# Macaron layer on one core: the first feed-forward's tiles are listed by batch, and batch 0's preparation for attention stands inside its loop

## What was changed

The tiles of feed-forward 1 are listed by batch of the first token that falls in them: for each expert the tiles that hold tokens of batch 0 come first (at most 23 tiles in all), then those that begin in batch 1, and so on. The shared expert of batches 2 and 3 is done in four pieces of 256 tokens at steps 3, 10, 17 and 24 of the loop. All six folds are in the loop. Batch 0's y rows are gathered and combined at steps 30 to 43, its rows are normalised and turned at steps 40 to 46, its first product with the folded weights is made at steps 47 and 48 and its first values at step 49. The one-hots are made by one operation each for every tile of tokens and choice (64 operations of 128 or 48 elements a partition) in place of six over many at once. The diff, cut to its core:

```diff
-    FOLD_STEPS = (12, 24, 36)
-    FOLD_LOADS = {8: 1, 16: 2, 28: 3, 40: 4}
-    LAST_FOLD_UNIT = 1
-    FOLD_PLACE = (0, 1, 0, 1, 0, 0)
+    FOLD_STEPS = (8, 15, 22, 29, 32, 36)
+    FOLD_LOADS = {8: 1, 10: 2, 17: 3, 24: 4, 30: 5}
+    FOLD_PLACE = (0, 1, 0, 1, 0, 1)
+    PIECE_STEPS = (3, 10, 17, 24)
+    PIECES = 2 * (B - EARLY_SHARED)
+    FIRST_TILES = TB * TOPK + E - 1
+    FIRST_GATHERS = {30: 0, 32: 1, 33: 2, 35: 3, 36: 4, 38: 5, 39: 6, 41: 7}
+    FIRST_COMBINES = {33: 0, 36: 1, 39: 2, 42: 3}
+    FIRST_SCALES = {37: 0, 43: 1}
+    FIRST_NORMS = {40: 0, 44: 1}
+    FIRST_TURNS = {41: 0, 45: 1}
+    FIRST_RSTD = 41
+    FIRST_G_STEPS = {47: 0, 48: 1}
+    FIRST_VALUES_STEP = 49
...
-                    pe.matmul(rank[:, NT, :], ones[:], half_tile[:], start=False, stop=False, skip_group_check=True)
+                    pe.matmul(rank[:, NT:, :], ones[:], half_tile[:].unsqueeze(1).to_broadcast([P, B, E]), start=False,
+                              stop=False, skip_group_check=True)
                 for t in range(t0, t1):
-                    m = pe.matmul(rank[:, t + 1:NT + 1, :], ones[:],
-                                  choice[:, t, :].unsqueeze(1).to_broadcast([P, NT - t, E]), start=False,
+                    end_at = RANKED - t // TB
+                    m = pe.matmul(rank[:, t + 1:end_at, :], ones[:],
+                                  choice[:, t, :].unsqueeze(1).to_broadcast([P, end_at - t - 1, E]), start=False,
                                   stop=(t == NT - 1), skip_group_check=True)
...
+            def piece_gu(p):
+                b, half = EARLY_SHARED + p // 2, p % 2
+                at = slice(half * PAIR, (half + 1) * PAIR)
+                if p == 0:
+                    pe.wait_ge(s_indexed, 1)
+                else:
+                    pe.wait_ge(s_fold_lo, p)
+                for side in range(2):
+                    lhs = [[(w_hi, w_lo)[part][:, E * WCOLS + k * GU + side * F:E * WCOLS + k * GU + (side + 1) * F]
+                            for part in range(2)] for k in range(KH)]
+                    rhs = [[front_x[0][b][:, part, k, at] for part in range(2)] for k in range(KH)]
+                    m = three_pass(bank[FRONT_BANK][:, side * PAIR:(side + 1) * PAIR], lhs, rhs)
+                m.then_inc(s_sg, 1)
+
+            def piece_y(p):
+                pe.wait_ge(s_slo, EARLY_SHARED + p + 1)
+                at = E * WCOLS + KH * GU
+                for q in range(2):
+                    m = three_pass(bank[FRONT_BANK][:, q * H:(q + 1) * H],
+                                   [[piece_hT[:, part, q * P:(q + 1) * P] for part in range(2)]],
+                                   [[w_hi[:, at:at + H], w_lo[:, at:at + H]]])
+                m.then_inc(s_sy, 1)
...
+                if s in PIECE_STEPS:
+                    piece_gu(PIECE_STEPS.index(s))
+                if s - 3 in PIECE_STEPS:
+                    piece_y(PIECE_STEPS.index(s - 3))
                 if s in FOLD_STEPS:
                     fold(next(folded))
+                if s in FIRST_TURNS:
+                    first_turn(FIRST_TURNS[s])
+                if s in FIRST_G_STEPS:
+                    first_g(FIRST_G_STEPS[s])
+                if s == FIRST_VALUES_STEP:
+                    attn_values(0, 0, 0, 0)
 
             ffn(0, between1)
 
-            shared_gu(0, 2)
-            shared_gu(0, 3)
-            fold(next(folded))
-            shared_y(0, 2)
-            shared_y(0, 3)
-            first_turn(0)
-            fold(next(folded))
-            first_g(0, 0)
-            first_turn(1)
-            first_g(1, 0)
-            first_g(0, 1)
-            first_g(1, 1)
...
+            def piece_silu(p):
+                act.wait_ge(s_sg, EARLY_SHARED + p + 1)
+                act.activation(piece_h, bank[FRONT_BANK][:, 0:PAIR], ACT.Silu).then_inc(s_ssilu, 1)
+
+            def piece_hi(p):
+                act.wait_ge(s_smul, EARLY_SHARED + p + 1)
+                act.wait_ge(s_sy, 2 * EARLY_SHARED + p)
+                act.copy(piece_hT[:, 0], bank[FRONT_BANK][:, PAIR:2 * PAIR]).then_inc(s_shi, 1)
...
+            def piece_mul(p):
+                up = bank[FRONT_BANK][:, PAIR:2 * PAIR]
+                dve.wait_ge(s_ssilu, EARLY_SHARED + p + 1)
+                dve.tensor_tensor(up, up, piece_h, ALU.mult).then_inc(s_smul, 1)
+
+            def piece_lo(p):
+                dve.wait_ge(s_shi, EARLY_SHARED + p + 1)
+                dve.tensor_tensor(piece_hT[:, 1], bank[FRONT_BANK][:, PAIR:2 * PAIR], piece_hT[:, 0].bitcast(F32),
+                                  ALU.subtract).then_inc(s_slo, 1)
+
+            def piece_sink(p):
+                t = EARLY_SHARED * TB + 2 * p
+                rows = x_sb[:, t:t + 2, :]
+                dve.wait_ge(s_sy, 2 * EARLY_SHARED + p + 1)
+                dve.wait_ge(s_row_norm, t + 2)
+                dve.scalar_tensor_tensor(out=rows, in0=bank[FRONT_BANK][:].rearrange("p (i h) -> p i h", i=2), scalar=0.5,
+                                         in1=rows, op0=ALU.mult, op1=ALU.add).then_inc(s_ssink, 1)
...
+            def list_tiles():
                 nonlocal routed
+                dve.wait_ge(s_xn_out, 16 * B)
+                dve.wait_ge(s_pair_t, FRONT_PAIRS)
+                dve.memset(class_cum[:, 0, :], ROUND).then_inc(s_route, 1)
+                dve.memset(seg_first[:, 0:1], 0.0).then_inc(s_route, 1)
+                routed += 2
+                dve.wait_ge(s_route, routed)
                 dve.wait_ge(s_rank, 2)
-                chained(dve.tensor_scalar(rounded[:, 1:], rank[:, NT, :], (P + 1) / 2.0, ROUND, ALU.max, ALU.add))
-                chained(dve.tensor_tensor_scan(ends[:], unrounds[r], rounded[:], 0.0, ALU.add, ALU.add))
-                chained(dve.tensor_tensor(where, rank[:, 0:NT, :], starts.unsqueeze(1).to_broadcast([P, NT, E]),
-                                          ALU.add))
-                chained(dve.tensor_tensor(work, picks[r], where.unsqueeze(1).to_broadcast([P, TOPK, NT, E]), ALU.mult))
+                cum = class_cum[:].rearrange("p c e -> p (c e)")
+                chained(dve.tensor_scalar(class_cum[:, 1:, :], rank[:, RANKED - 1:NT - 1:-1, :], (P + 1) / 2.0, ROUND,
+                                          ALU.max, ALU.add))
+                dve.tensor_tensor_scan(seg_first[:, 1:], cum[:, E:], cum[:, 0:LISTED], 0.0, ALU.add, ALU.subtract).then_inc(
+                    s_route, 1)
+                dve.tensor_scalar(class_start[:], class_cum[:, 0:B, :], -ROUND, None, ALU.add).then_inc(s_route, 1)
+                routed += 2
+                dve.wait_ge(s_route, routed)
+                dve.tensor_tensor(seg_back[:], class_start[:],
+                                  seg_first[:, 0:LISTED].rearrange("p (c e) -> p c e", e=E), ALU.subtract).then_inc(s_route, 1)
+                routed += 1
+                at, parts = 0, []
+                for c in range(1, B):
+                    n = NT - c * TB
+                    parts.append(beyond[:, at:at + n, :])
+                    at += n
+                    dve.tensor_tensor(parts[-1], rank[:, c * TB:NT, :], class_start[:, c:c + 1, :].to_broadcast([P, n, E]),
+                                      ALU.is_ge).then_inc(s_route, 1)
+                    routed += 1
+                dve.wait_ge(s_route, routed)
+                dve.tensor_tensor(seg_step[:], seg_back[:, 1:], seg_back[:, 0:B - 1], ALU.subtract).then_inc(s_route, 1)
+                dve.tensor_tensor(where, rank[:, 0:NT, :], seg_back[:, 0:1, :].to_broadcast([P, NT, E]),
+                                  ALU.subtract).then_inc(s_route, 1)
+                routed += 2
+                dve.wait_ge(s_route, routed)
+                for c in range(1, B):
+                    dve.tensor_tensor(parts[c - 1], parts[c - 1],
+                                      seg_step[:, c - 1:c, :].to_broadcast([P, NT - c * TB, E]), ALU.mult).then_inc(s_route, 1)
+                    routed += 1
+                dve.wait_ge(s_route, routed)
+                for c in range(1, B):
+                    chained(dve.tensor_tensor(where[:, c * TB:], where[:, c * TB:], parts[c - 1], ALU.subtract))
+
+            def slots():
+                nonlocal routed
+                chained(dve.tensor_tensor(work, picks[0], where.unsqueeze(1).to_broadcast([P, TOPK, NT, E]), ALU.mult))
...
-            def pick_tiles(r):
-                shape = [P, NT, TOPK, SLOT_TILES + 1]
-                if r == 0:
-                    dve.wait_ge(s_xn_out, 16 * B)
-                    dve.wait_ge(s_pair_t, FRONT_PAIRS)
-                else:
-                    dve.wait_ge(s_pair_t, 2 * FRONT_PAIRS - BATCH_PAIRS)
-                    dve.wait_ge(s_g, 2 * B * HEADS)
-                dve.tensor_tensor(pick_tile[:], tile_at[:].unsqueeze(1).unsqueeze(1).to_broadcast(shape),
-                                  tiles[r].rearrange("p k t -> p t k").unsqueeze(3).to_broadcast(shape),
-                                  ALU.is_equal).then_inc(s_tile_at, 1)
-
```

(178 more changed lines are left out.)

182 lines of the change are left out of this document (73 added, 109 removed).

## The program it belongs to

```python
def ffn(x):                                   # T = 2048, H = 256, F = 128, E = 16, K = 2
    scores = sigmoid(x @ gate_w)
    _, selected = top_k(scores + expert_bias, 2)
    w = take(scores, selected); w = w / (w.sum(-1) + 1e-20)
    comb = zeros((T, E)).at[arange(T)[:, None], selected].add(w)
    shared = silu(x @ shared_gate_w) * (x @ shared_up_w) @ shared_down_w
    for e in range(E):
        g, u = split(x @ experts_gate_up[e], 2)
        routed += comb[:, e:e+1] * (silu(g) * u @ experts_down[e])
    return shared + routed

def attn(x):                                  # per batch: 512 tokens, 3 heads of 256
    Q, K, V = x @ Wq[h].T, x @ Wk[h].T, x @ Wv[h].T
    w = softmax(Q @ K.T / sqrt(256), axis=2)
    return mean_h(w @ V) @ fc_w.T + fc_b

x = x + 0.5 * ffn(layernorm(x))
x = x + attn(layernorm(x))
x = x + 0.5 * ffn(layernorm(x))
```

## The kernel as it stood

| | before |
|---|---|
| median of 3 runs (lowest to highest) | 507.37 us (507.04 to 507.48) |
| span of the profiled execution | 536.1 us |
| TensorE busy | 452.1 us (84%) |
| VectorE busy | 341.1 us (64%) |
| GpSimd busy | 277.8 us (52%) |
| ScalarE busy | 264.5 us (49%) |
| mean granted TensorE clock | 0.949 |

### One profiled run, no edit

One profiled execution on the slowest core, in us unless ns is written; L12 is line 12 of the kernel. 1 busy time (PEld: TensorE's weight loads), 2 busy tenths in 40 slices (PEclk: granted clock), 3 DMA queues, 4 the chain that ended last, 5 costly groups with the idle time before them and its releaser, 6 DMA issues. The chain is left out here.

```text
span 536.1 us, 10128 instructions
## 1 busy us (share of the span) xinstructions
PE 452.1 (84%) x2951; PEld 398.7 (74%) x2951; DVE 341.1 (64%) x1053; ACT 264.5 (49%) x708; POOL 277.8 (52%) x322
## 2 busy tenths in 40 slices
PE   1676799999778899999999999989878579999872
PEld 1454688888658789989888888888767467888761
DVE  5489565555347575367557765775767657666658
ACT  3855266666423455445444453544345334666640
POOL 5368755554064653375336648477481552555560
PEclk9977799999987999999999999999999869999996
DMA  8762366566521100021101111013014453455857
GB/s 294 248 186 98 120 197 175 154 204 123 153 80 56 44 20 1 1 59 31 31 1 40 40 42 53 32 58 106 21 64 143 146 198 109 144 163 169 281 171 245
DMA packets 44468, 60.33 MB, mean 113 GB/s; under 512 B 6080, under 2 KB 36800, under 8 KB 44416
## 3 DMA queue, kind: packets, MB, share of 16 engines
q1 hardware_dynamic: 34688, 37.11, 21.9%
q0 software_dynamic: 7584, 20.98, 13.1%
q10 hardware_dynamic: 2144, 1.60, 0.9%
HBM read 34.75 MB, written 24.91 MB: 111 GB/s over the span
## 5 line engine op out<-in xcount | busy, mean ns | idle before, releaser
L2098 POOL TENSOR_TENSOR e_sp<-raw,e_sp 128x512 fp32r<-128x512 f32 x48 | 62.2, 1295 | 70.2 <-ACT e_sp L1164 69.6
L400 PE MATMUL bank<-v_sp,e_sp 128*128 128x256 f32 x576 | 77.2, 284 | 3.0 <-DVE x_sb L1703 2.0
L400 PEld LDWEIGHTS bank<-v_sp,e_sp 128*128 128x128 f32 x576 | 74.3, 191 | 6.7 <-issue 2.8
L400 PE MATMUL bank<-g_sp,xT 128*128 128x512 f32 x288 | 74.8, 395 | 0.1
L2024 POOL DMA_INDIRECT pair_dram<-raw,slot_i x47 | 45.9, 976 | 46.6 <-ACT raw L1055 30.4
L2062 POOL DMA_INDIRECT raw<-xn_dram,gather_at x47 | 45.5, 968 | 35.3 <-PE bank L406 21.2
L1187 ACT ACTIVATE raw<-bank,softmax_row 128x512 f32<-128x512 f32 x48 | 33.2, 691 | 55.2 <-DVE softmax_row L1853 54.8
L400 PEld LDWEIGHTS bank<-g_sp,xT 128*128 128x128 f32 x288 | 51.7, 189 | 9.4 <-issue 0.2
L400 PE MATMUL bank<-w_hi,e_sp 128*128 x188 | 52.3, 300 | 1.7 <-DVE e_sp L1672 0.7
L400 PE MATMUL bank<-w_hi,xt_late 128*128 x188 | 48.1, 318 | 4.7 <-DVE xt_late L1676 4.0
L1672 DVE TENSOR_TENSOR e_sp<-bank,e_sp 128x128 fp32r<-128x128 f32 x94 | 27.3, 290 | 37.5 <-ACT e_sp L1025 27.3
(11 more groups left out here) (287 smaller groups left out, 1107.7 us busy)
## 6 DMA issues: line engine op xcount, KB each, us to landing
stage<-slab_dram SPq DMA_DIRECT2D x47, 136.0 KB
y_dram<-stage SPq DMA_DIRECT2D x47, 128.0 KB
late_pair<-pair_dram SPq DMA_DIRECT2D x16, 256.0 KB, 3.8
slab_dram<-stage SPq DMA_DIRECT2D x17, 136.0 KB
stage<-in_w_pack SPq DMA_DIRECT2D x6, 384.0 KB, 4.4
stage_more<-in_w_pack SPq DMA_DIRECT2D x6, 384.0 KB, 3.1
x_sb<-in_x SPq DMA_DIRECT2D x4, 512.0 KB, 7.9
xn_dram<-xn_all SPq DMA_DIRECT2D x4, 512.0 KB, 5.0
```

The lines of the kernel that those rows point to most:

```text
L400: m = pe.matmul(dst, lhs[k][l], rhs[k][r], start=(first and k == 0 and i == 0), stop=(last and k == n - 1 and i == 2), skip_group_check=True)
L2098: pool.tensor_tensor(e_sp[:, i, 1, :], e32[:, i, :], e_sp[:, i, 0, :].bitcast(F32), ALU.subtract).then_inc(s_e_lo, 1)
```

## On the chip

The kernel now needs 0.91% more time.

| | before | with the change |
|---|---|---|
| median (lowest to highest), 11 runs each | 507.48 us (507.01 to 511.53) | 513.16 us (511.38 to 513.72) |
| ratio, 95% interval | | 1.0091, 1.0071 to 1.0111 |
| span of the profiled execution | 536.1 us | 512.1 us |
| TensorE busy | 452.1 us | 438.7 us |
| VectorE busy | 341.1 us | 352.0 us |

The kernel became slower by 0.9%, where 501.2 us was forecast. The profiled execution of before spans 536.1 us where its timed runs take 507, and it was longer in the stretch in question too, so the kernel before was profiled once more in the experiments (507.0 us), and differences are taken from that second profile.

A forecast was written before the change was run, and what follows sets the result against it. The loop and attention were taken as TensorE-bound. Moves -9, filled idle time -1, new waits +3 and routing +1 summed to -6, so 501.2 us, range 496 to 505.5; chance of faster 0.84.

The forecast's parts named there:

- Moving shared experts, folds and batch 0's preparation into the loop: First feed-forward's loop up to attention's first scores: 29.5 us go, 18.4 us of work move in, 2 us of drain stay; 9 us gained.
- filled idle time: Expert loop of the first feed-forward: filling some of its 8.5 idle TensorE us may give 1 us more.
- new waits: Expert loop: combines, statistics and normalisation stand between expert tiles in VectorE's order; 3 us of new TensorE waits.
- the late fold: Behind attention's first scores: one fold moves from there into the loop, 1.9 us gained.
- The stretch that goes: Between the first feed-forward's last expert matmul and attention's first scores (145.5 to 173.1 us): 27.6 us go.
- Listing: Routing, ahead of the one-hots: about 14 short operations added, some 2.3 us.
- The one-hots: Routing on VectorE: 64 short operations take 6.4 us, where six operations took 8.7 us.
- routing in all: Routing: TensorE no longer waits 3.3 us for the last long one-hot, but all listing precedes it; 1 us lost.
- The 0.1 us each: Routing on VectorE: estimated time of each of the 64 short one-hot operations.
- The strongest other way in the prediction: Short operations cost 0.2 us each (6.4 us more), loop stalls TensorE 8 us, not 3: 512.6 us; chance of slower 0.11.

## Afterwards

### Why the prediction was wrong

The main cause of the measured outcome, 513.16 us against 507.48, is the making of the one-hots by 64 short VectorE operations in place of six long ones: they cost more themselves, and they and the expert count ahead of them wait for GpSimd. The token table (gather_at), which releases the gathers of the tokens' rows, was ready at 60.7 us instead of 49.8, 10.9 us late. TensorE could not fill that time: from 34 to 62 us it waited 7.6 us for the one-hots and 4.9 us for the expert count, where before it waited 3.1 us for the one-hots. With the short operations alone put into the kernel before, the token table was 10.7 us late and the kernel took 519.41 us beside 508.16; with the long ones put back into the changed kernel it came 7.6 us earlier and the kernel took 506.09 us, against 508.16 for the kernel before.

*Moving shared experts, folds and batch 0's preparation into the loop was to gain 9 us, 1 more by filled idle time, less 3 by new waits: 7 us, of which 1.9 behind attention's first scores by the late fold, so 5.1 ahead of them.* Right in direction and nearly in size ahead of the scores: from the token table to the first scores the changed kernel takes 107.9 us and the kernel before 113.7, a gain of 5.8 us. Two terms inside were off, in opposite directions. The stretch that goes was read as 27.6 us from the recorded profile; from the last store of y (the experts' results) to the first scores it held 26.9 us there, but 22.5 us in the second profile of the same kernel, where TensorE had clock 1.00 and its longest wait for a shared expert's halves was 1.5 us and not 3.2. And the 3 us of new waits on VectorE did not come: for the lo halves of the gated tiles (e_sp) TensorE waited 1.5 us in the changed kernel, and 2.8 us before the change. That the sum came out so near is in part luck.

*Behind the first scores the late fold was to give 1.9 us.* From there to the end both kernels take 343.5 us: nothing was gained. In the first 30 us of it TensorE waited 2.7 us for VectorE's lo halves of the values (v_sp), and 1.8 us before the change; where the rest of the 1.9 us went is open.

*Listing was to cost 2.3 us.* From the first operation behind the ranks to the lanes of all pairs, it took 5.8 us and 2.8 us before the change (35.78 to 41.55, 36.37 to 39.14): 3.0 us, a little more.

*The one-hots were to take 6.4 us as 64 short operations in place of 8.7, and routing in all was to lose 1 us.* This is the step that failed. Expert count and one-hots took 17.9 us (41.59 to 59.47), and 9.4 us before (39.17 to 48.61): 8.4 us more, in two main parts. With the 3.0 us of listing, and a start 0.6 us earlier, this makes the 10.9 us, but for rounding.

- The operations themselves: eight lane one-hots take 1.30 us from start to start and eight tile ones 1.61, so 0.16 and 0.20 us each and 11.6 us for the 64, against 8.2 us for the six long ones: 3.4 us. The tile one-hots have most of it, 6.4 us against 3.7. The 0.1 us each was an estimate with no row of a like operation behind it. The Trainium skill (VectorE: DVE Perf Modes, "The TRN2 errata — SBUF-src ops pay a fixed extra latency per instruction") says that the latency of SBUF is exposed between instructions, so that many small tiles pay it each and one large tile pays it once. The trace agrees as far as it goes: an operation on 48 elements takes no less time than one on 128 (0.20 and 0.16 us), though the first has a second arithmetic step.
- Waits for GpSimd, 4.8 us: the count's first two operations (1.91 and 1.75 us, against 0.29 and 0.23 with their scratch in PSUM) ended with a GpSimd weight split, and a group of eight tile one-hots (3.33 us against 1.70) was stretched by nearly the length of one. No term of the prediction had this. Five of the six long operations of before read an operand in PSUM, and ran beside the splits; the sixth, a multiply in SBUF, took 2.05 us in the midst of two splits (which took 5.11 us, where another two took 3.64), and 1.74 us in the changed kernel with the long ones, where it began ahead of the split. The Trainium skill (SBUF — State Buffer, "SBUF: two separate sides") says that a VectorE operation in a two-port mode, or one with two SBUF inputs against a GpSimd operation that reads SBUF, takes a port pair shared with GpSimd under an exclusive lock, for the whole instruction. The runs agree: with one operand of each of the 64 in PSUM, and the count's scratch there, none waited, though the one-hots then cost 4.1 us more and the kernel took 513.09 us beside 509.03 for the kernel before. So the short operations lose to the long ones with the waits or without.

The remaining 0.2 us of the 8.4 is the longer expert count.

The strongest other way in the prediction, 512.6 us, had the first part (0.2 us each, 6.4 us more) and paired it with stalls inside the loop that were not there; the waits for GpSimd took their place in routing. That it came within 0.6 us of the 513.16 measured is luck. The loss of 10.9 us in routing less 5.8 us gained behind it is the 5.1 us by which the profiled executions differ.

The range of 496 to 505.5 us fell with the same step: it stands on the chain from ranks to gathers, and passed its whole delay on. With the short operations alone gather_at was 10.7 us late and the span 11.4 us longer. The terms of the sum, -9 - 1 + 3 + 1 = -6, give 501.4 us from the 507.37 of before and not 501.2; that changes nothing here.

What stays open: how much of the 5.8 us each moved piece brings, and what listing without the moves would do; neither was tried. Listing and moves together, with the long one-hots, took 506.09 us beside 508.16, so the part of the change that was meant to gain does gain.

### What to carry to other kernels

Before splitting a VectorE operation into many, find a row of an operation of that size and form, with its start-to-start time, and multiply; and look at what GpSimd runs in the same stretch, since an operand that leaves PSUM for SBUF can turn an operation that ran beside GpSimd into one that waits for it. Cost work on the serial chain in front of a pipeline apart from work that fills it: here 10.9 us on the chain outweighed the 5.8 us won by moving whole groups of matmuls into the loop. Look also at where an operation falls in time: without listing the short one-hots began under GpSimd's splits and waited, with listing they began behind three of them, and the token table was 10.7 and 10.9 us late. When the profiled execution is well off the timed ones (536.1 against 507 us), read stretches from it with a wider margin.

### What the runs showed of the hardware

- An operation of 64 float32 elements on SBUF alone took 1.91 and 1.75 us beside GpSimd tensor_tensor operations, and 0.29 and 0.23 us with PSUM as scratch, while two of those ran (40.82 to 44.42 us).
- Not every operation in SBUF alone waits: a TENSOR_REDUCE of 512 float32 elements into 32 took 0.69 us at 40.32 us, beside the GpSimd splits that ran from 39.86 us, and 0.69 us at 37.99 us in the kernel before, when GpSimd ran nothing.
- The wait goes both ways. With the long one-hots in the changed kernel, VectorE's multiply of 1536 elements in SBUF (49.11 us, 1.74 us) was running when GpSimd's split began at 49.39 us; the split took 3.15 us and not 1.80.
- A PSUM operand is not free for short operations: a lane one-hot of 128 elements takes 0.26 us from start to start with its input as float32 in PSUM, and 0.16 us with float16 in SBUF. Place and type changed together; the two were not tried apart.
